# Windowed attention: padding keys of the edge windows folded into three, both edges of a slot in one group

**Profiler page.** One profiled execution on the slowest core, in us unless ns is written; L12 is line 12 of the kernel. 1 busy time (PEld: TensorE's weight loads), 2 busy tenths in 40 slices (PEclk: granted clock), 3 DMA queues, 4 the chain that ended last, 5 costly groups with the idle time before them and its releaser, 6 DMA issues.

```text
span 348.5 us, 10554 instructions
## 1 busy us (share of the span) xinstructions
PE 337.8 (97%) x4462; PEld 256.6 (74%) x4462; DVE 201.2 (58%) x479; ACT 150.2 (43%) x334; POOL 99.1 (28%) x186
## 2 busy tenths in 40 slices
PE   5999999999998999999999999999999899999997
PEld 3467788889976538977946778878987653998566
DVE  5646668777767500136773667877686750136482
ACT  3474155555556532024257315555556652202330
POOL 4000508985312039200000050998531204000000
PEclk9899999999999999999999999999999999999999
DMA  7972000000002003020021000000000000000002
GB/s 222 392 266 61 3 11 15 10 5 4 3 13 116 23 0 115 0 68 2 0 92 33 26 3 13 12 9 4 5 5 4 2 0 2 0 2 0 2 0 90
DMA packets 10304, 14.22 MB, mean 41 GB/s; under 512 B 3537, under 2 KB 7985, under 8 KB 10258
## 3 DMA queue, kind: packets, MB, share of 16 engines
q1 hardware_dynamic: 9634, 13.47, 12.1%
q10 hardware_dynamic: 624, 0.09, 0.2%
HBM read 11.30 MB, written 0.79 MB: 35 GB/s over the span
## 4 chain that ended last, share of the span: by engine, by line
PE 89%; DVE 7%; issue 1%; ACT 1%; DMA 1%; DVEq 0%
PE banks L965 18%; PE banks L937 12%; PE banks L1058 9%; PE banks L1076 9%; PE banks L984 7%; PE banks L894 6%; PE banks L857 5%; PE banks L828 2%; PE banks L1242 2%; PE banks L1089 2%; PE banks L817 2%; PE banks L1136 2%; PE banks L870 2%; PE banks L1106 1%; PE banks L1163 1%; PE banks L1189 1%
## 5 line engine op out<-in xcount | busy, mean ns | idle before, releaser
L1328 ACT ACTIVATE arena<-banks 128x392 f32<-128x392 f32 (+2 forms) x144 | 62.5, 486 | 50.3 <-PE banks L965 50.3
L937 PE MATMUL banks<-attention_arena 32*128 32x196 f32 x384 | 49.3, 356 | 0.9 <-DVE negmax L1505 0.4
L1508 DVE TENSOR_REDUCE negmax<-banks 128x4 f32<-128x784 f32 x40 | 39.0, 975 | 15.5 <-PE banks L937 15.3
L965 PE MATMUL banks<-attention_arena 32*128 32x196 f32 x384 | 47.2, 341 | 0.4 <-ACT arena L1328 0.4
L965 PE MATMUL banks<-attention_arena,keys 32*128 32x196 f32 x384 | 44.3, 323 | 0.0
L937 PE MATMUL banks<-keys,attention_arena 32*128 32x196 f32 x384 | 43.9, 323 | 0.0
L965 PEld LDWEIGHTS banks<-attention_arena 32*128 32x128 f32 x384 | 30.2, 183 | 6.6 <-issue 4.8
L1058 PE MATMUL banks<-yT,fc 128*128 128x512 f32 (+1 forms) x96 | 33.3, 607 | 0.0
L1076 PEld LDWEIGHTS banks<-fc,arena 128*128 128x128 f32 x192 | 31.1, 190 | 1.5 <-ACT arena L1342 1.5
L965 PEld LDWEIGHTS banks<-attention_arena,keys 32*128 32x128 f32 x384 | 32.1, 184 | 0.0
L1076 PE MATMUL banks<-fc,arena 128*128 128x192 f32 x192 | 31.7, 327 | 0.0
(11 more groups left out here) (172 smaller groups left out, 655.8 us busy)
## 6 DMA issues: line engine op xcount, KB each, us to landing
fc<-in_fc SPq DMA_DIRECT2D x2, 768.0 KB, 5.4
fc<-in_fc SPq DMA_DIRECT2D x2, 576.0 KB, 5.4
attention_arena<-negmaxT SPq DMA_DIRECT2D x68, 1.0 KB
rel<-in_rel SPq DMA_DIRECT2D x2, 448.0 KB, 5.5
x_tok<-in_x SPq DMA_DIRECT2D x4, 192.0 KB, 4.2
inverse<-in_inverse SPq DMA_DIRECT2D x1, 768.0 KB
edge_rel<-negmaxT SPq DMA_DIRECT2D x48, 0.5 KB
inverse<-in_space_back SPq DMA_DIRECT2D x1, 768.0 KB, 4.9
```

The source lines that it names most:

```text
L937: ins = mm(o, asking, asked, start=not with_rel, stop=bool(with_rel))
L965: last = mm(m.bank[4 + j][:, cols * tile:cols * (tile + 1)], keys_of(slot, b, j, tile)[with_rel], queries_of(slot, b, j)[with_rel], start= ...
L1328: run(m.probsT[:, n % P_RING, j, 0:cols], m.bank[4 + j][:, 0:cols], ACT.Exp).then_inc(s.probs, 1)
L1508: dve.tensor_reduce(at[:, 4 * part:4 * part + 4].rearrange("k (j a) -> k j a", a=2), m.banks[:, 2 * part:2 * part + 2, 0:2 * MAIN_KEYS].re ...
```

**Timings so far.**

- median of 3 runs: 350.39 us (349.31 to 350.5)
- span of the profiled execution: 348.5 us
- TensorE busy: 337.8 us, 97% of the span
- VectorE busy: 201.2 us, 58%
- ScalarE busy: 150.2 us, 43%
- GpSimd busy: 99.1 us, 28%
- chain that ended last: TensorE 89%, VectorE 7%, ScalarE 1%

**Reference program.**

```python
y = layer_norm(x)                                # 4 images of 16 x 16 places, 192 channels
win = pad(y, to 28 x 28) cut into windows of 14 x 14      # 4 per image: 196 real, 28, 28 and 4 real places
q, k, v = win @ qkv_w + qkv_b                    # 12 heads of 16 channels
attn = q @ k.T * scale + rel_h[q, key row] + rel_w[q, key column]
o = softmax(attn) @ v                            # padding places are keys too: k and v are then the biases
x = x + (o cut back to 16 x 16) @ proj_w + proj_b
x = x + gelu(layer_norm(x) @ fc1_w + fc1_b) @ fc2_w + fc2_b
```

**Modification.** The padding keys of an edge window are three rectangles of (row, column) in the window. For each rectangle the sum over its keys of exp(4 rel_h + 4 rel_w) is the product of a sum over rows and a sum over columns, so the rectangle becomes one key whose rel score is the sum of two logarithms. GpSimd copies the rel rows of both edges into one tile; VectorE turns that tile, takes maxima over the two parts of each axis, GpSimd subtracts them, ScalarE takes the exponential, VectorE sums, ScalarE takes the logarithm, VectorE adds the maximum back, GpSimd adds the pairs into three new rows, and VectorE turns the tile back. The steps are put between those of the loop's first groups. The corner windows' places are divided over both lists, so that each has 120 queries and 123 keys, one tile. Both edges of a slot form one group whose two halves stand where a main window's two tiles stand: 15 groups per layer. Some semaphores of the layer norm are merged.

```diff
-EDGE_QUERIES = (RIGHT, LOW)
-EDGE_KEYS = (RIGHT + WIN * (WIN - EDGE), LOW + CORNER_PADS + (WIN - EDGE) * WIN)
+EDGE_REAL = SIDE_REAL + 2 * CORNER
+PADS = 3
+EDGE_KEYS = EDGE_REAL + PADS
...
-GROUPS += [(slot, b) for slot in range(SLOTS) for b in (RIGHT_WIN, LOW_WIN)]
+GROUPS += [(slot, EDGES) for slot in range(SLOTS)]
...
+                for e in range(2):
+                    for slot in range(SLOTS):
+                        for to, of in zip(in_pieces(m.edgeR[:, slot, e], e), pieces(m.r[:, slot], e)):
+                            ins = pool.tensor_copy(to, of)
+                    ins.then_inc(edge_rows, 1)
...
+                def shift_pads():
+
+                    pool.wait_ge(edge_rows, edge_row(l, "largest"))
...
+                        pool.tensor_tensor(m.padexp[:, :, :, at], rel[:, :, :, at], least, ALU.subtract).then_inc(edge_rows, 1)
+
+                def pad_rows():
+
+                    pool.wait_ge(edge_rows, edge_row(l, "scaled"))
+                    for n, (part_h, part_w) in enumerate(((0, 1), (1, 0), (1, 1))):
+                        pool.tensor_tensor(m.edgeT[:, :, PAD_ROW + n], m.padlog[:, :, 0, part_h], m.padlog[:, :, 1, part_w], ALU.add).then_inc(edge_rows, 1)
...
                 edge(0)
+                shift_pads()
                 edge(1)
+                pad_rows()
...
-                            e, keys = b - IMAGES, EDGE_KEYS[b - IMAGES]
-                            o = m.bank[j][0:queries(b), 0:keys]
+                            e = step // 2
+                            o = m.bank[j][0:EDGE_REAL, EDGE_KEYS * e:EDGE_KEYS * (e + 1)]
...
-                        last = mm(m.bank[4 + j][:, cols * tile:cols * (tile + 1)], keys_of(slot, b, j, tile)[with_rel],
-                                  queries_of(slot, b, j)[with_rel], start=not with_rel, stop=bool(with_rel))
+                        last = mm(m.bank[4 + j][key_rows(b), cols * tile:cols * (tile + 1)], keys_of(slot, b, j, tile)[with_rel],
+                                  queries_of(slot, b, j, tile)[with_rel], start=not with_rel, stop=bool(with_rel))
...
+                    if n == 0:
+                        act.wait_ge(edge_rows, edge_row(l, "shifted"))
+                        run(m.padexp[:], m.padexp[:], ACT.Exp, scale=4.0).then_inc(edge_rows, 1)
+                    elif n == 1:
+                        act.wait_ge(edge_rows, edge_row(l, "summed"))
+                        run(m.padlog[:], m.padsum[:], ACT.Ln).then_inc(edge_rows, 1)
...
+                def turn_rows():
+
+                    dve.wait_ge(edge_rows, edge_row(l, "low_copied"))
+                    dve.transpose(m.edgeT[:].rearrange("k n c -> k (n c)"), m.edgeR[:].rearrange("k s e q -> k (s e q)")).then_inc(edge_rows, 1)
...
+                def log_pads():
+
+                    dve.wait_ge(edge_rows, edge_row(l, "logged"))
+                    dve.scalar_tensor_tensor(m.padlog[:], m.padmax[:], 4.0, m.padlog[:], ALU.mult, ALU.add).then_inc(edge_rows, 1)
...
+                turn_rows()
                 take_max(2 * FIRST)
+                take_pad_max()
                 for n in range(N_GROUPS):
+                    if n == 1:
+                        sum_pads()
+                    elif n == 2:
+                        log_pads()
+                    elif n == 3:
+                        turn_rows_back()
                     if n + AHEAD < N_GROUPS:
                         take_max(2 * (n + AHEAD) + 1)
```

More of the change, by code:

```diff
@@ L49 @@
 MAIN_KEYS = WIN * WIN
-RIGHT = IMAGES * WIN * EDGE
-LOW = IMAGES * EDGE * SIDE
-MAX_ROW, ONE_ROW = 2 * WIN, GROUP - 1
-EDGE_QUERIES = (RIGHT, LOW)
-CORNER_PADS = EDGE * (WIN - EDGE)
-EDGE_KEYS = (RIGHT + WIN * (WIN - EDGE), LOW + CORNER_PADS + (WIN - EDGE) * WIN)
-CODED = 128 + CORNER_PADS
+MAX_ROW, PAD_ROW, ONE_ROW = 2 * WIN, 2 * WIN + 1, GROUP - 1
+SIDE_REAL = IMAGES * WIN * EDGE
+CORNER = EDGE * EDGE
+EDGE_REAL = SIDE_REAL + 2 * CORNER
+PADS = 3
+EDGE_KEYS = EDGE_REAL + PADS
+WINDOWS = IMAGES + 2
+PAD_BLOCKS = SLOTS * 2 * 4
 BIG = 1e30
@@ L99, in _edge_places @@
 def _edge_places():
[L101 to L105, removed]
-def _edge_keys():
-    real, pads = _edge_places()
-    return np.stack([_keys([(r % WIN, w % WIN) for b, r, w in real[e]] + pads[e], 3 * 128) for e in range(2)], 1)
+    right = [(b, r, w) for b in range(IMAGES) for r in range(SIDE if b < 2 else WIN) for w in range(WIN, SIDE)]
@@ new lines, in _edge_places @@
+    low = [(b, r, w) for b in range(IMAGES) for r in range(WIN, SIDE) for w in range(WIN if b < 2 else SIDE)]
+    return right, low
+def _edge_keys():
+    out = np.zeros((GROUP, 2, EDGE_KEYS), np.float32)
+    out[MAX_ROW] = 1.0
+    for e, real in enumerate(_edge_places()):
+        for at, (b, r, w) in enumerate(real):
+            out[r % WIN, e, at] = out[WIN + w % WIN, e, at] = 4.0
+    for n in range(PADS):
+        out[PAD_ROW + n, :, EDGE_REAL + n] = 1.0
+    return np.tile(out, (4, 1, 1))
@@ L113, in _edge_codes @@
 def _edge_codes():
-    real, _ = _edge_places()
-    asking, asked = np.zeros((2, 32, 2, 2, 128), np.float32), np.zeros((2, 32, 2, 2, CODED), np.float32)
-    asking, asked = asking[0], asked[0]
+    asking, asked = np.zeros((32, 2, 2, EDGE_REAL), np.float32), np.zeros((32, 2, 2, EDGE_KEYS), np.float32)
     for kind in range(2):
[L119 to L123, removed]
+        rows = HD * (1 - kind) + np.arange(WINDOWS)
+        for e, real in enumerate(_edge_places()):
+            for at, (b, r, w) in enumerate(real):
+                one = rows[IMAGES + b % 2 if r >= WIN and w >= WIN else b]
+                asking[one, kind, e, at] = 1.0
@@ L124, in _edge_codes @@
                 asked[rows, kind, e, at] = -BIG
-                asked[rows[one], kind, e, at] = 0.0
-        asked[rows[:IMAGES], kind, 1, LOW:LOW + CORNER_PADS] = -BIG
+                asked[one, kind, e, at] = 0.0
+            asked[rows[:IMAGES], kind, e, EDGE_REAL + 1 - e] = -BIG
     return np.tile(asking, (4, 1, 1, 1)), np.tile(asked, (4, 1, 1, 1))
@@ L257, with weighed_cols, blocks @@
 OUT_AT = {b: GROUPS.index((SLOTS - 1, b)) + 1 for b in range(IMAGES)}
-EDGES = [n for n, (_, b) in enumerate(GROUPS) if b >= IMAGES]
+STEPS = 4
 def queries(b):
[L263 to L271, removed]
+    return MAIN_KEYS if b < EDGES else EDGE_REAL
+def weighed_cols(b):
+    return MAIN_KEYS if b < EDGES else 2 * EDGE_REAL
+def blocks(b):
+    return -(-weighed_cols(b) // 32)
 FIRST = 2
@@ L289, in quarter, with edge_masked, edge_ready, edge_row @@
     return range(-(-steps * q // 4), -(-steps * (q + 1) // 4))
-R_EDGES = SLOTS
-EDGE_ROWS = 5 * IMAGES
+EDGE_ROWS = 2 * 6 + 2 * 5
 MOVED = {1: (0, 1), 2: (2, 3), 3: (4, 5), 4: (6, 7), 5: (8,), 6: (9,)}
[L297 to L302, removed]
+def edge_masked(slot):
+    return 2 * slot + 1
+def edge_ready(slot):
+    return 2 * slot + 2
+ROW_STEPS = dict(right_copied=1, low_copied=1, turned=1, largest=2, shifted=2, raised=1, summed=2, logged=1, scaled=1, filled=PADS, back=1)
+def edge_row(l, step):
+    names = list(ROW_STEPS)
+    return l * sum(ROW_STEPS.values()) + sum(ROW_STEPS[n] for n in names[:names.index(step) + 1])
+def stats_taken(g):
+    return 9 * g + 4
+def means_taken(g):
+    return 9 * g + 8
+def variances_taken(g):
+    return 9 * g + 9
 def out_bank(b):
@@ L365, in build @@
         m.xn = sb("normed", [128, TILES, CH])
-        m.v = sb("v_and_ones", [128, TILES + 3, SLOTS * V_STEP])
-        m.edgeQ = sb("edge_q", [128, SLOTS, 2, 128])
+        m.v = sb("v_and_ones", [128, TILES + 2, SLOTS * V_STEP])
+        m.edgeQ = sb("edge_q", [128, SLOTS, 2, EDGE_REAL])
         m.edgeR = sb("edge_rel", [128, SLOTS, 2, 128])
-        m.edgeK = sb("edge_k", [128, SLOTS, 2, 3 * 128])
+        m.edgeK = sb("edge_k", [128, SLOTS, 2, EDGE_KEYS])
+        m.edgeT = sb("edge_rel_turned", [128, PAD_BLOCKS, GROUP])
+        m.padmax = sb("pad_max", [128, PAD_BLOCKS, 2, 2])
+        m.padexp = sb("pad_exp", [128, PAD_BLOCKS, 2, WIN])
+        m.padsum = sb("pad_sum", [128, PAD_BLOCKS, 2, 2])
+        m.padlog = sb("pad_log", [128, PAD_BLOCKS, 2, 2])
         m.stats = sb("stats", [128, TILES, 6])
@@ L375, in build @@
         m.negmaxT = sb("negmaxT", [128, M_RING, 32])
[L376 to L380, removed]
+        m.o = sb("o_and_sums", [128, 2, 8 * 32])
+        m.turned = sb("o_turned", [128, 2, 8 * 32])
+        m.recip = sb("recip", [128, 2, 8])
+        m.inverse = sb("inverse_sums", [128, 2, 8 * 32])
+        m.part = sb("divided_part", [128, 2, 2 * EDGE_REAL])
         m.q_bias = sb("q_bias", [128, 2, SLOTS])
@@ L478, in attention_sems @@
                 n = stage(f"ln{l}_{k}")
-                n.stats, n.mean, n.var, n.std, n.rstd, n.done = (sem(f"ln{l}_{k}_{q}") for q in ("stats", "mean", "var", "std", "rstd", "done"))
+                n.stats, n.std, n.rstd, n.done = (sem(f"ln{l}_{k}_{q}") for q in ("stats", "std", "rstd", "done"))
                 s.ln.append(n)
@@ L491, in build @@
         A = [attention_sems(0), attention_sems(1)]
+        edge_rows = sem("edge_rows")
```

(127 more changed lines are left out.)

86 lines of the change are left out of this document (37 added, 49 removed).

**Estimate beforehand.** The prediction took TensorE to bound the attention loop: some 12.5 us gross per layer, 25 in both, less 5 of new TensorE waits, leaves about 20 us saved. It forecast 330 us, range 323 to 339.

**Effect.** The edit saved 4.2% of the run time.

The kernel takes 334.9 us (median of 4 runs, 333.93 to 337.13) against 349.85 us before on the same chip. The ratio is 0.9584, 95% interval 0.9533 to 0.9634: about 15 us less, 7.5 per attention layer. The profiled execution took 337.13 us, its span is 335.3 us. Outside the loops nothing was gained: from the last interleaved weigh (the products of the exponentials with the values) of the second layer to the end of the span it is 348.5 - 260.73 = 87.77 us before and 335.3 - 247.62 = 87.68 after, and from that of the first layer to the second layer's first weigh 116.15 and 116.35, so the merged semaphores of the layer norm have no visible part in the result.

What follows compares the result with a forecast made beforehand.

Steps and rivals of the forecast that it cites:

- TensorE bounds the loop and an edge group costs as much as a main group: Attention loop: TensorE sets the time, 3.75 us per edge group; removing three iterations saves about 11.25 us per layer.
- Another 1.2 us per layer for the edge groups that are left: Remaining edge groups: the iteration where short turns meet short scores saves about 1 us, weighs of 16 records a few tenths.
- gross gain: Attention loop: three iterations removed plus shorter remaining edge groups save some 12.5 us per layer, 25 in both.
- VectorE's new steps cost TensorE 2 to 3 us per layer: Ahead of the maxima TensorE waits for: some 3.7 us of added VectorE steps cause 2 to 3 us of waits per layer.
- slack of 0.72 us per group: Main groups of the attention loop: VectorE has only 0.72 us per group free for added steps.
- Switching between exponential and logarithm: ScalarE in the first groups: switching adds to a VectorE blockage, together losing more than 12.5 us per layer; chance of slower 0.04.
- slow case: First groups: small steps block VectorE a whole iteration each and function switching adds, giving about 354 us; chance of slower 0.04.
- predicted 20 us: Whole kernel, both attention layers: net saving left after 5 us of new TensorE waits is taken from 25 us gross.

**Why the prediction came near, and which of its steps failed.**

The main cause of the outcome: three of the eighteen groups per attention layer are gone, each worth one TensorE-bound iteration of 3.75 us, 11.2 us per layer, and 3.9 us per layer are given back in two iterations because ScalarE loads two tables for one logarithm. With the logarithm replaced by a copy, and all else of the change kept, the kernel took 328.17 us against 350.58 before it, 22.4 us less; with the logarithm it is 349.85 - 334.9 = 15 us less.

- **TensorE bounds the loop and an edge group costs as much as a main group: right.** Before, the weighs (TensorE's products of the exponentials with the values, one per group) of the edge stretch stood 3.75 us apart on the mean. With the logarithm left out the stretch from the first weigh to the last that the loop interleaves shrinks from 48.46 to 37.28 us in the first layer and from 48.46 to 37.24 in the second: 11.2 us each, almost exactly 3 x 3.75.
- **Another 1.2 us per layer for the edge groups that are left: wrong.** The prediction took the iteration in which both kinds of score products (queries on partitions, `score`; keys on partitions, `turn`) are short to be about 1 us shorter, and the smaller weighs to save a few tenths. The weighs around its first half, where short meets short, stand 79.53 - 75.75 = 3.78 us apart, those of the other edge groups 3.54 to 3.71. The reading of the trace, not tested by itself: of that iteration only the first half has short matmuls on both sides, and the second half's turns begin at 78.48, when ScalarE has just ended the exponentials of the group before (two of them from 77.55 take 0.89 us); the halves that follow are paced by the scores of the next main group, which have 196 columns as before. From the weigh of the last main group ahead of the edges to that of the last edge group it went from 22.51 to 10.82 us, 0.4 more than three iterations, so a few tenths did come; but the main groups ahead of them took 26.46 us with the logarithm left out, against 25.95 before, and why is not shown. So the gross gain was 11.2 us per layer and not 12.5: 2.6 us of the miss.
- **VectorE's new steps cost TensorE 2 to 3 us per layer: wrong, it was 0.4.** The durations of these steps for the padding rows were about right (0.97 us a transpose, 0.90 us a pair of reductions), but nearly all of them fit. With the logarithm left out, VectorE is busy for 3.14 of the 3.79 us between the first two weighs, and the stretch is as long as before. With the entire chain of small steps left out the kernel took 328.25 us, the same as with only the logarithm left out; the traces show the chain's cost as 0.45 and 0.36 us in the two layers, most of it ahead of the first weigh. The slack of 0.72 us per group that the prediction took was a mean; the steps are spread over four iterations, and at the start VectorE has no sums of finished groups to invert yet (it was busy for 2.15 of 3.78 us between the first two weighs before).
- **Switching between exponential and logarithm: named in the prediction's slow case only, absent from its sum, and it was the real cost.** The two loads take 1.28 us each and the logarithm 0.28; ScalarE's pauses between the exponentials of a group are 0.46 us, so most of the 2.9 us delays the next exponentials, and TensorE stands for 2.29 us. The weighs of groups 0 and 1 are 6.08 us apart in place of 3.78. One such logarithm put into the kernel before, with nothing waiting for its result and none of VectorE's new steps, brought nearly the same two stretches (5.98 and 5.43 us) and 356.66 us against 350.58.
- **The clock: not in the prediction.** After the wait the granted clock falls to its lower level, 1.2 GHz in place of 2.4, and a pair of matmul records takes 0.31 us in place of 0.15. The stretch to the next weigh takes 5.36 us at a mean clock of 0.68, 1.56 more than before. With eleven matmuls whose result nobody reads put into the wait the clock stayed at 1.00 and the stretch took 3.79 us.

The sum now: 2 x 11.2 - 2 x (2.30 + 1.56) = 14.7 us, measured 14.95. (The chain's first steps cost another 0.2 and 0.3 us ahead of the first weigh, and behind the two slow stretches the loop is quicker by as much than with the logarithm left out.) The predicted 20 us was 5 too many: 2.6 from a gross gain put too high, and 2.7 from a loss of 3.86 us per layer where 2.5 was taken, and that for another reason. That the time still came near is partly luck: what was set aside for VectorE, which hardly needed it, covered most of a loss that the sum did not hold.

The Trainium skill, "ScalarE: Activation LUTs", section "Table sets: the hidden batching unit", says to batch calls by table set, because going from one set to another costs a load; the two ACT_TABLE_LOAD of the trace around one logarithm agree. The same section says that one set holds both exponential and logarithm, so that a logarithm followed by an exponential needs one load. In this trace a load stands ahead of the logarithm and another between it and the next exponential, 1.28 us each; the measurement decides.

The Trainium skill, "TensorE: Matmul & The Clock Gate", section "Part 1: The HAM clock gate", says that "the default state is throttled, and activity releases the throttle". The trace agrees: 0.68 after a wait of 2.29 us, 1.00 with the wait filled.

**What to carry to other kernels.**

A new function on ScalarE is to be priced with the table loads on both sides of it when its neighbours are the exponentials that TensorE waits for: here 0.28 us of arithmetic cost 3.9 us per layer. When TensorE is the bound, a wait can cost more than its length, because the matmuls behind it may run at half clock: 2.3 us of wait became 3.9. And groups that run interleaved with others are best counted whole: taking three groups out gave three iterations, while making the remaining ones smaller gave 0.4 us per layer where 1.2 was forecast; that their neighbours kept the pace is the reading of the trace, not tested.

**What the runs showed of the hardware beyond that.**

The load of a table took 1.28 us and the next operation began 0.02 us behind it (52.18 + 1.28 = 53.46, logarithm at 53.48). The Trainium skill, "ScalarE: Activation LUTs", section "What ACT_TABLE_LOAD costs", gives about 1283 ns for the load, which agrees, and a further 1380 ns of drain for each switch. No such pause is seen here: from the end of one exponential (52.17) to the start of the next (55.07) it is 2.9 us, two loads and the logarithm.

The start-up varies between executions by as much as some of the effects studied. In the window from 8 to 22 us the granted clock was 1.00, 0.88 or 0.76, and the first six records of the projection took 2.81 us (three of the six profiles), 4.5 (two) or 5.46 (the profile after). The stage of the relative positions behind it began at 24.72 us after the change and at 23.07 before it. With these 1.65 us the difference of the two spans, 13.2 us, becomes 14.85, near the 14.95 of the medians.
